# TensorE's tiles as a loop of two tiles a turn

**Trace summary.** How to read it: one execution, slowest core, us unless ns; L and a number is a source line. 1 busy time by engine, 2 the same in 40 slices (tenths; PEclk the granted TensorE clock), 3 DMA queues, 4 the chain that set the end, 5 groups by cost and what they waited for, 6 DMA issues and landing times.

```text
span 505.9 us, 6968 instructions
## 1 busy us (share of the span) xinstructions
PE 458.8 (91%) x2307; PEld 377.4 (75%) x2307; DVE 404.8 (80%) x668; ACT 388.1 (77%) x774; POOL 356.7 (71%) x369
## 2 busy tenths in 40 slices
PE   0989895989999999999999999999999999999988
PEld 0986673777877778788778777777887788777666
DVE  6742449978889898989888898989798888978666
ACT  0162698969888888979797888889797988889694
POOL 5787778777777777777777777777777777777100
PEclk9999997999999999999999999999999999999999
DMA  7955784122222222222222222222222222222000
GB/s 156 189 124 36 144 197 140 6 8 7 9 9 7 7 8 7 10 8 8 7 8 7 10 7 8 7 8 7 9 8 8 7 8 8 9 7 8 2 0 2
DMA packets 21492, 15.49 MB, mean 31 GB/s; under 512 B 12837, under 2 KB 19794, under 8 KB 21330
## 3 DMA queue, kind: packets, MB, share of 16 engines
q0 software_dynamic: 11648, 3.19, 18.8%
q1 hardware_dynamic: 6805, 9.86, 8.2%
q10 hardware_dynamic: 3005, 2.01, 1.9%
HBM read 14.83 MB, written 0.21 MB: 30 GB/s over the span
## 4 chain that ended last, share of the span: by engine, by line
POOL 54%; issue 19%; ACT 10%; PE 10%; DVE 6%; DMA 1%; POOLq 0%; DVEq 0%
POOL emb L484 54%; ACT z_hi L577 3%; ACT ps_s L584 3%; DVE z_lo L790 1%; PE ps_y L1184 1%; ACT z_hi L579 1%; PE ps_q L1098 1%; PE ps_y L1185 1%; PE ps_q L1099 1%; PE ps_q L1100 1%; ACT room_a L583 1%; DVE ps_y L931 1%; PE ps_s L1084 1%; DVE one_hot L920 1%; PE ps_mlp L1169 1%
## 5 line engine op out<-in xcount | busy, mean ns | idle before, releaser
L484 POOL DMA_INDIRECT emb<-rows,idx_raw x364 | 356.3, 979 | 113.5 <-issue 110.6
L790 DVE TENSOR_TENSOR z_lo<-ps_s,z_hi 128x512 fp32r<-128x512 f32 (+1 forms) x192 | 132.0, 688 | 62.0 <-ACT ps_s L584 59.5
L577 ACT ACTIVATE z_hi<-ps_s 128x512 fp32r<-128x512 f32 (+1 forms) x192 | 113.9, 593 | 26.9 <-PE ps_s L1084 24.7
L584 ACT ACTIVATE ps_s<-ps_s 128x512 f32<-128x512 f32 (+1 forms) x192 | 113.6, 592 | 0.8
L1098 PE MATMUL ps_q<-z_lo,zw_hi 128*127 128x512 f32 (+1 forms) x192 | 81.8, 426 | 9.1 <-DVE z_lo L790 7.1
L1184 PE MATMUL ps_y<-look_hi,one_hot 128*128 128x442 f32 x208 | 75.0, 360 | 13.7 <-DVE one_hot L920 13.4
L1084 PE MATMUL ps_s<-xt,pick 128*128 128x512 f32 (+1 forms) x192 | 77.9, 408 | 5.8 <-DVE xt L781 4.1
L1100 PE MATMUL ps_q<-z_hi,zw_hi 128*127 128x512 f32 (+1 forms) x192 | 76.6, 399 | 0.0
L1099 PE MATMUL ps_q<-z_hi,zw_lo 128*127 128x512 f32 (+1 forms) x192 | 76.2, 397 | 0.0
L1185 PE MATMUL ps_y<-look_lo,one_hot 128*128 128x442 f32 x208 | 73.0, 352 | 0.0
L1184 PEld LDWEIGHTS ps_y<-look_hi,one_hot 128*128 128x128 f32 x208 | 39.1, 188 | 20.2 <-issue 17.1
(11 more groups left out here) (190 smaller groups left out, 720.6 us busy)
## 6 DMA issues: line engine op xcount, KB each, us to landing
emb<-rows,idx_raw POOLq DMA_INDIRECT x364, 3.0
w_space<-rows SPq DMA_DIRECT2D x2, 728.9 KB
m_space<-rows SPq DMA_DIRECT2D x2, 728.9 KB
w_space<-key_scratch SPq DMA_DIRECT2D x1, 1408.0 KB, 7.4
w<-cin_w SPq DMA_DIRECT2D x2, 416.0 KB, 6.0
w<-cin_w ACTq DMA_DIRECT2D x2, 416.0 KB, 8.8
w_space<-cin_w SPq DMA_DIRECT2D x2, 416.0 KB, 10.2
w_space<-cin_w ACTq DMA_DIRECT2D x2, 416.0 KB, 9.7
```

The source lines that it names most:

```text
L484: pool.indirect_dma_start(emb[t % EMB][:, f, :], None, rows, bass.IndirectOffsetOnAxis(row_ix[:, t, f:f + 1], 0)).then_inc(gathered[t] if ...
L577: act.activation(z_hi[0:k, c, :], ps[0:k, :], ACT.Square)
L584: act.activation(ps[0:k, :], ps[0:k, :], ACT.Square).then_inc(hi_ready, 1)
L790: z = dve.tensor_tensor(z_lo[0:k, u % NC, :], ps, z_hi[0:k, u % NC, :].bitcast(F32), ALU.subtract)
```

**Old kernel.**

| | us |
|---|---|
| time of the profiled execution | 507.73 |
| its span | 505.9 |
| TensorE busy (PE) | 458.8 (91%) |
| VectorE busy (DVE) | 404.8 (80%) |
| ScalarE busy (ACT) | 388.1 (77%) |
| GpSimd busy (POOL) | 356.7 (71%) |

**Computes.**

```python
emb = embed_table[f_ix, x_idx]                      # 2048 x 26 x 16
lin1 = w1_table[f_ix, x_idx].sum(axis=1, keepdims=True) + w1_bias
s = emb.sum(axis=1)
fm = 0.5 * ((s * s).sum(-1) - (emb * emb).sum(axis=(1, 2)))[:, None]
h = jax.nn.relu(emb.reshape(n, 416) @ mlp_w1 + mlp_b1)
h = jax.nn.relu(h @ mlp_w2 + mlp_b2)
mlp_out = h @ mlp_w3 + mlp_b3
x0 = emb.transpose(0, 2, 1)
last, feats = x0, []
for W in (cin_w0, cin_w1, cin_w2):
    last = jnp.einsum('ndl,ndf,klf->ndk', last, x0, W)
    feats.append(last)
cin_result = jnp.concatenate(feats, axis=-1).sum(axis=1) @ lin_w + lin_b
return lin1 + fm + mlp_out + cin_result
```

**Modification.** TensorE's program for tiles 0 and 1 and for tiles 14 and 15 stays written out. Tiles 2 to 13 become a loop of six turns with two tiles each. Inside it the values waited for are computed from the loop's register. Bank numbers can't depend on a register there, so the ring's order becomes one that repeats every two tiles: fills 0 to 4 of an even tile take banks 0, 1, 2, 0, 1 and of an odd tile 0, 2, 1, 0, 2; fills 5 to 13 go on with 0, 2, 1 (even) or 0, 1, 2 (odd). The distance back to the same bank (`since`) is 3 for most fills, 2 for fill 5 (unit 3) of each tile and 4 for fill 6. ScalarE and VectorE follow the new bank numbers and stay written out. The first transpose of a half writes 78 rows instead of 52.

```diff
+        def ring_of(b, n):
+
+            one, two = (2, 1) if b else (1, 2)
+            if n < NX + NC:
+                return (0, one, two, 0, one)[n]
+            return (0, two, one)[(n - NX) % NC]
+
+        def since(b, n):
+
+            j, d = NPROD * b + n, 1
+            while ring_of((j - d) % (2 * NPROD) // NPROD, (j - d) % NPROD) != ring_of(b, n):
+                d += 1
+            return d
...
 
                 q, c = divmod(u, NC)
-                ps, k = ps_s[s_no(t, u) % RING], (P, P, LIN)[c]
+                ps, k = ps_s[ring_of(t % 2, NX + u)], (P, P, LIN)[c]
                 act.wait_ge(filled, s_no(t, u) + 1)
                 act.activation(z_hi[0:k, c, :], ps[0:k, :], ACT.Square)
...
             def z_low(t, u):
                 k = CK[u % NC]
                 dve.wait_ge(hi_ready, s_no(t, u) + 1)
-                ps = ps_s[s_no(t, u) % RING][0:k, :]
+                ps = ps_s[ring_of(t % 2, NX + u)][0:k, :]
                 z = dve.tensor_tensor(z_lo[0:k, u % NC, :], ps, z_hi[0:k, u % NC, :].bitcast(F32), ALU.subtract)
...
-            def ring_bank(k):
-                if k >= RING:
-                    pe.wait_ge(lo_ready, k - RING + 1)
-                return ps_s[k % RING]
-
-            def x_half(t, h):
-                ps = ring_bank(x_no(t, h))
-                pe.wait_ge(by_pos_ready, 2 * t + h + 1)
+
+            def ring_bank(t, b, n, early=False):
+                d = since(b, n)
+                if not early or NPROD * t + n >= d:
+                    pe.wait_ge(lo_ready, NPROD * t + (n - d + 1))
+                return ps_s[ring_of(b, n)]
+
+            def x_half(t, b, h, early=False):
+                ps = ring_bank(t, b, h, early)
+                pe.wait_ge(by_pos_ready, 2 * t + (h + 1))
+                pe.wait_ge(tables_in, 16)
                 for c in range(4):
                     d = 2 * (4 * h + c)
-                    mm = pe.transpose(ps[0:XR, c * P:(c + 1) * P],
-                                      by_pos[:, d:d + 2, :].rearrange("p d f -> p (d f)"), ident)
+
+                    n = 3 if c == 0 else 2
+                    mm = pe.transpose(ps[0:n * F, c * P:(c + 1) * P],
+                                      by_pos[:, d:d + n, :].rearrange("p d f -> p (d f)"), ident)
                 mm.then_inc(filled, 1)
 
-            def picked(t, u):
+            def picked(t, b, u, early=False):
                 q, c = divmod(u, NC)
                 h, e = divmod(q, 2)
-                ps = ring_bank(s_no(t, u))
+                ps = ring_bank(t, b, NX + u, early)
                 if u in (1, 2):
                     pe.wait_ge(x32_ready, 2 * t + u)
                 if c == 0:
-                    pe.wait_ge(lo_ready, x_no(t, h) + 1)
-                pe.matmul(ps[0:CK[c], :], pick[:, e, c * P:c * P + CK[c]], xt[t % 2][:, 4 * h:4 * h + 4, :],
+                    pe.wait_ge(lo_ready, NPROD * t + (h + 1))
+                pe.matmul(ps[0:CK[c], :], pick[:, e, c * P:c * P + CK[c]], xt[b][:, 4 * h:4 * h + 4, :],
                           start=True, stop=True).then_inc(filled, 1)
 
-            def main(t, u):
+            def main(t, u, first=False):
                 q, c = divmod(u, NC)
                 h, e = divmod(q, 2)
-                g, k = NQ * t + q, CK[c]
+                k = CK[c]
                 ps = ps_q[q % 2][0:NROW, :]
-                if c == 0:
-                    if g >= 2:
-                        pe.wait_ge(q_bank_free, g - 1)
-                pe.wait_ge(lo_ready, s_no(t, u) + 1)
+                if c == 0 and (not first or q >= 2):
+                    pe.wait_ge(q_bank_free, NQ * t + (q - 1))
+                pe.wait_ge(lo_ready, NPROD * t + (NX + u + 1))
                 hi_x, lo_x = z_hi[0:k, c, :], z_lo[0:k, c, :]
                 hi_w, lo_w = zw_hi[0:k, c, 0:NROW], zw_lo[0:k, c, 0:NROW]
                 pe.matmul(ps, hi_w, lo_x, start=(c == 0), stop=False)
                 pe.matmul(ps, lo_w, hi_x, start=False, stop=False)
                 mm = pe.matmul(ps, hi_w, hi_x, start=False, stop=(c == NC - 1))
                 if c == 1:
-                    if q == 0 and t:
+                    if q == 0 and not first:
                         pe.wait_ge(tri_added, t)
                     w = slice(LO * (1 - h), LO * (1 - h) + XK)
                     pe.matmul(ps_t[0:XK, :], zt_hi[:, e, w], lo_x, start=(q == 0), stop=False)
...
-            def sum_products(t):
-
-                if looked_by(t + 1):
-                    pe.wait_ge(looked, looked_by(t + 1))
+            def sum_products(t, done):
+
+                pe.wait_ge(looked, done)
                 pe.wait_ge(folds, t + 1)
-                pe.matmul(ps_y[:, YCOL + t:YCOL + t + 1], folded[0:NROW, :], ones[0:NROW, :],
+                pe.matmul(ps_y[:, bass.ds(t + YCOL, 1)], folded[0:NROW, :], ones[0:NROW, :],
                           start=True, stop=True).then_inc(y_done, 1)
...
-            def hidden1_whole(t):
-                if t:
+            def hidden1_whole(t, b, first=False):
+                if not first:
                     pe.wait_ge(mlp_done, t)
-                x = xt[t % 2]
-                pe.wait_ge(lo_ready, x_no(t, 1) + 1)
+                x = xt[b]
+                pe.wait_ge(lo_ready, NPROD * t + 2)
                 for c in range(C8):
                     pe.matmul(ps_mlp[:, 0:H], x[0:XK, c, :], m1_hi[0:XK, c, :], start=(c == 0), stop=False)
 
...
-            def look_rows(t, i):
-                n = look_no(t, i)
-                if n < LOOKS:
+            def look_rows(t, i, first=False):
+                n = LOOKS * t + (i - LOOKS * FIRST_LOOK)
+                if first:
                     pe.wait_ge(look_lo_ready, i + 1)
-                if n:
+                if not first or i:
                     pe.wait_ge(looked, n)
                 pe.wait_ge(one_hot_ready, n + 1)
                 for j in range(SHARES):
                     ws = slice(j * WIDE * R, min((j + 1) * WIDE, COLS) * R)
                     o = ps_y[:, 0:ws.stop - ws.start]
-                    pe.matmul(o, one_hot[n % 2][:, j, :], look_hi[i][:, ws], start=(j == 0), stop=False)
-                    mm = pe.matmul(o, one_hot[n % 2][:, j, :], look_lo[i][:, ws], start=False, stop=(j == SHARES - 1))
+                    pe.matmul(o, one_hot[i % 2][:, j, :], look_hi[i][:, ws], start=(j == 0), stop=False)
+                    mm = pe.matmul(o, one_hot[i % 2][:, j, :], look_lo[i][:, ws], start=False, stop=(j == SHARES - 1))
                 mm.then_inc(rows_out, 1)
...
-            for t in range(T):
-                after = t + 1 if t + 1 < T else None
+            def tile(t, b, looking, early=False, first=False):
+
                 for u in range(NU):
-                    more = after is not None and after < T - 1
-                    if more and u == 10:
-                        x_half(after, 1)
-                    if more and u == 11:
-                        picked(after, 0)
-                    main(t, u)
-                    if more and u == 9:
-                        x_half(after, 0)
+                    if u == 10:
+                        x_half(t + 1, 1 - b, 1, early)
+                    if u == 11:
+                        picked(t + 1, 1 - b, 0, early)
+                    main(t, u, first)
+                    if u == 9:
+                        x_half(t + 1, 1 - b, 0, early)
                     if u + NC < NU:
-                        picked(t, u + NC)
+                        picked(t, b, u + NC, early)
                     if u == 2:
-                        hidden1(t)
-                    if u == 3 and t:
-                        sum_products(t - 1)
+                        hidden1(t, b, first)
+                    if u == 3 and not first:
+                        sum_products(t - 1, LOOKS * t + (1 + LOOKS * (LEAD - FIRST_LOOK)) if looking else look_no(T - 1, LOOKS))
                     if u == 4:
                         hidden1_transposed(t)
-                    if u == 8 and after is None:
-                        hidden2(t)
-                    if looks(t + LEAD):
-                        if u in ROWS:
-                            look_rows(t + LEAD, ROWS[u])
-                if after is None:
-                    sum_last()
-                elif after < T - 1:
-                    hidden2(t)
-                    picked(after, 1)
-                    picked(after, 2)
-                else:
-                    hidden2(t)
-                    free = ring_bank(s_no(after, 0))
-                    keep_warm(free, WARM_LAST[0])
-                    x_half(after, 0)
-                    x_half(after, 1)
-                    keep_warm(free, WARM_LAST[1])
-                    picked(after, 0)
-                    picked(after, 1)
-                    hidden1_whole(after)
-                    picked(after, 2)
+                    if looking and u in ROWS:
+                        look_rows(t + LEAD, ROWS[u], early)
+                hidden2(t, first)
```

(77 more changed lines are left out.)

**Effect.** Run time stayed within half a per cent, up by 0.37%.

The changed kernel takes 510.67 us, the median of 24 runs (508.16 to 512.93); the kernel before takes 508.46 us in 24 runs on the same chips (506.42 to 510.89). The ratio is 1.0037 with a 95% interval of 1.0023 to 1.005: slower by 2.2 us. The profiled execution of the changed kernel took 511.66 us with a span of 509.9 us, against 507.73 and 505.9 us before, so the two spans lie 4.0 us apart, in the direction of the medians but further.

What follows compares the result with a forecast made beforehand. GpSimd's gathers were taken to bound the kernel until about 363 us, then ScalarE, VectorE and TensorE. 2 us from early tiles plus 2 us from tiles 12 and 13 gave 508.06 + 4 = 512 us, range 507 to 524.

Steps and rivals of the forecast that it cites:

- GpSimd paces until 363 us, behind that TensorE has nothing free: Chain of waits: through GpSimd's gathers until 359.96 + 3.20 us, then ScalarE, VectorE and TensorE alone; nothing free in tiles 12 to 15.
- The tile of 27.5 us: Tile length behind the gathers' part of the chain, taken as paced by ScalarE, VectorE and TensorE, with nothing free for TensorE.
- The 28.0 us of earlier tiles: Tile length while the chain runs through gathers; claimed to leave some 0.5 us a tile free for TensorE.
- The count of tiles: Early tiles exceed their free 0.5 us by about 0.5 us over some eight tiles; tiles 12 and 13 pay in full.
- The new ring's wait for unit 1 swallows the one-hot wait: TensorE's unit 3 matmul starts 0.9 to 1.0 us later; a 0.91 us one-hot wait swallows all but 0.1 us.
- Register waits cost 0.1 to 0.4 us a tile: TensorE's sequencer: some fifty waits a tile take values from registers, mostly behind running matmuls; guessed 0.1 to 0.4 us a tile.
- A branch costs 1 to 2 us: TensorE: five taken branches back to the loop body's start, each guessed to stall 1 to 2 us, partly under the ring's wait.
- strongest way to the other side: Code fetched ahead across the branch and register work hidden: early tiles stay paced by gathers, 508 us; within 0.5% had 35%.

**Why the time rose by 2.2 us, and where the prediction was right and wrong.**

The main cause: GpSimd's gathers pace this kernel, and the loop made more of them wait for VectorE: behind 100 us, 21 gathers are over 1.0 us long instead of 12, and the stretching adds 3.7 us. A tile's 22 gathers take 22 x 1.25 = 27.5 us when nothing disturbs them. A gather that starts 0.06 to 0.5 us after the start of a one-hot pass (VectorE, both inputs in SBUF) is stretched from 0.94 to as much as 1.44 us. Inside the loop TensorE goes on 0.09 us sooner after a late one-hot pass (0.74 us after its start, written out 0.83 us), and the fourth pass of a tile comes 0.06 us sooner after the third (6.71 against 6.77 us). In five of the loop's twelve tiles the fourth pass so stands 0.07 to 0.10 us ahead of a gather; before, it stood at most 0.03 us ahead, and only one such gather waited. In the changed kernel each of the five waits some 0.47 us; this shifts the gathers against the next tile's passes, and two more of them wait there, some 0.3 and 0.2 us. In the profiles the 286 gathers from tile 3 on take 3.6 us more from first to last start, and the first starts 0.5 us later; the span is 4.0 us longer. From the last gather's start to the end it is 36.0 us before and 35.9 us after, and 35.7 to 35.9 us in every other run with all gathers, so the end of the program follows the last gather. Two experiments show that this, and not TensorE's code, is what costs. With the one-hot passes replaced by one-input reductions of the same 0.68 us no gather is over 0.954 us, and the kernels take 503.7 (before) and 504.38 us (changed). With one tiny reduction put ahead of the fourth pass, which makes it 0.08 us later, the changed kernel takes 507.9 us, less than its 510.67, with more work. A third shows that it takes the loop to do it: with the loop written out and the rest of the change kept, the kernel takes 507.94 us, and 10 gathers are over 1.0 us.

Point by point:

- **The forecast.** 512 us, 4 us more, was given, with 507 to 524 us as the range; 510.67 us was measured, 2.2 us more. Slower by over 0.5% had a chance of 60%, within 0.5% had 35%; the ratio of 1.0037 is within. That the number lies in the range is luck as to the mechanism: the sum was made of register waits and branches on TensorE, and with all of them in place, but one-hot passes 0.08 us later, the kernel takes 507.9 us.
- **"GpSimd paces until 363 us, behind that TensorE has nothing free" is wrong in its first half and right within 0.1 us a tile in its second.** The chain of waits followed another branch there, but ScalarE still waited 0.85 us for gathered rows at 390.68 us, and similarly (0.67 to 0.85 us) in each of the last three tiles that it copied in two halves. The tile of 27.5 us was read as the other engines' own pace; it is that of 22 undisturbed gathers. With eight gathers a tile left out the other engines need 27.4 us: the two paces differ by 0.1 us, which this chain didn't tell apart. The 28.0 us of earlier tiles, read as slack for TensorE, were gathers stretched by one-hot passes: seven of them between 231 and 363 us, 2.6 us in all over five tiles. The count of tiles was off too: at 22 gathers a tile from 110.85 us on, the rows that land at 363 us are tile 11's, so by its own rule nine tiles of the loop lay before that point and three behind, not eight and two.
- **"The new ring's wait for unit 1 swallows the one-hot wait" is right.** TensorE's waits for one-hot rows, 11.6 us between 150 and 450 us, are gone; waits of up to 0.6 us for unit 1 have come. The wait that swallowed the delay lay 9 us on (232.68 and 241.47 us), not a few matmuls. With the ring and all else but the loop, the kernel takes 507.94 us, ratio 0.9996 (0.9982 to 1.001).
- **"Register waits cost 0.1 to 0.4 us a tile" isn't borne out, and the sign is rather the other one.** Where a wait ends late, the loop's goes on 0.09 us sooner. With eight gathers a tile left out in both kernels a tile lasts 27.28 us in the changed one and 27.39 us in the one before, and the medians are 502.54 and 503.88 us: where the gathers don't pace, the whole change saves some 1.3 us (four runs each; the intervals overlap). The part of the register waits in it was not run apart. That the wait stands as an instruction of its own ahead of the weight load may be the reason; no run tried this.
- **"A branch costs 1 to 2 us" is several times too much.** From the last matmul of the second dense layer to the first product of the next tile it takes 1.35 us with a branch and 1.02 us without in the changed kernel, 0.33 us more, and 0.81 against 0.66 us, 0.15 us more, in the one with fewer gathers. The instruction queue fetched 8 blocks instead of 19, so the body isn't fetched again each turn. (The Trainium skill, page "Runtime: NRT & Kernel Launch", section "Instruction fetch mechanics", gives TensorE a buffer for 2048 instructions, filled in blocks of 256, and says that a taken branch to a target outside the current window of two such pages stalls for a fetch. The 8 blocks agree with a body that stays in the buffer; the window of two isn't borne out, as two tiles alone hold 257 matmuls and 257 weight loads.)
- **The step that was missing.** That a gather's length depends on what VectorE runs when it starts was in the trace of before, where 12 gathers behind 100 us are over 1.0 us long, at up to 1.47 us, each starting under a one-hot pass. The prediction has no term for it, and the two experiments above (one-hot passes replaced, or put 0.08 us later) put at least 1.5 of the 2.2 us on it. The "strongest way to the other side" (all hidden behind the gathers, 508 us) would have been the outcome but for this.

What stays open: the size. The profiles show 3.6 us more of gathers and the medians of 24 runs only 2.2 us; single runs spread by over 4 us in both kernels, which fits gathers that meet the passes differently from run to run, but each kernel has one profile. Nor is it shown why TensorE goes on 0.09 us sooner in the loop, or whether that is what brings the third one-hot pass and the fourth 0.06 us closer; written out again, the same program shows neither.

**What to carry to other kernels.**

Where an engine issues without a pause, as GpSimd did here with 0.30 us between gathers, its instruction durations are the time: compare their longest (1.44 us) with their median (0.94 us) before looking at any other engine's waits. A gain of 0.1 us off the pacing path can cost more than it saves when it moves a pass to where it delays the pacing engine, so look for passes with two SBUF inputs beside GpSimd's gathers. A loop on TensorE whose body isn't fetched again was cheap: mostly 0.15 us a turn with fewer gathers and 0.33 us with all.

**What the hardware showed unexpectedly.**

- A gather starting 0.06 to 0.5 us into a one-hot pass ends 1.50 us after the pass began (0.10 + 1.40, 0.20 + 1.29 us). If it starts up to 0.03 us into it, it takes 0.94 us and the pass 0.72 to 0.75 instead of 0.68 us, but for two cases of 1.47 us, both at 0.03 us. If the pass starts 0.05 us or more into the gather, both keep their length (0.68 and 0.94 us).
- From the start of a one-hot pass to TensorE's first matmul on it: 0.83 us with a wait on a constant, 0.74 us with a wait on a register's value, in tile after tile.
- A taken branch at the end of a body of two tiles: 0.15 to 0.18 us with fewer gathers, 0.33 us in the changed kernel (1.35 against 1.02 us).
